# Intermediates kept in PSUM, VectorE's small operations in other forms, powers on GpSimd and a new order, in a four-stage transformer kernel

## What was changed

Intermediates of the mixer (`dt`, the biased convolutions, the decays) and of the rotary step stay in the PSUM bank that they came from, and are worked on in place; the bank is released by their last reader. Small VectorE operations get other forms: an addition of a constant becomes a sum over pairs whose second element holds the constant, a minimum a reduction over such pairs, products of a few elements single-element operations, a comparison and the product with the gate one operation over rows with a gap. The sigmoid gates take a power of 1/e, so that the negation is left out. Two exponentials (`rate` and the first of the softplus) go from ScalarE to GpSimd as powers of e. `yoff` goes ahead of `u2` and `yd`, `first3` ahead of `max0`, `first4` ahead of `second0`; the tables and the second part of `w2` are loaded through ScalarE's queue, the convolution's weights have a semaphore of their own and come ahead of the mixer's other loads. Steps 9 to 12 use silu, steps 45 and 46 tanh. All numbers of `AT` are new, and so is the order on all engines; only the ones of a few mixer tracks are shown.

```diff
-        MIX_ORDER = ["dt", "bc", "xc", "cum", "g", "seg0", "seg1", "u2", "yd", "yoff", "hnT", "my"]
-        PAIR_ORDER = ["project", "spread0", "spread1", "first0", "first1", "first2", "max0", "first3", "second0", "first4", "first5",
+        MIX_ORDER = ["dt", "bc", "xc", "cum", "g", "seg0", "seg1", "yoff", "u2", "yd", "hnT", "my"]
+        PAIR_ORDER = ["project", "spread0", "spread1", "first0", "first1", "first2", "first3", "max0", "first4", "second0", "first5",
                       "second1", "max1", "second2", "second3", "second4", "second5"]
 
...
+
+        def dt_part(q, n):
+            c = 2 * ST * HEADS * n
+            return ring_of(("dt", q))[:, c:c + ST * HEADS].rearrange("p (t h) -> p t h", t=ST)
 
...
 
+        def rotated(q):
+            return pair_of(q, "project")[:, :].rearrange("p (n k s) -> p n k s", n=2, k=2)
+
...
-            "mexp": [46.58, 74.59],
-            "myd": [58.42, 84.73],
-            "myoff": [59.44, 85.75],
+            "mpow": [49.96, 72.52],
+            "mexp": [52.34, 73.58],
+            "myd": [60.8, 82.34],
+            "myoff": [59.6, 81.14],
...
-        DVE_PLO = [q * NU + n for q in range(NSEQ) for n in (2, 5)]
+        DVE_PLO = [5, 11]
         DVE_PHI = []
 
-        TANH_TIMES = [(AT["mexp"][0], AT["gelu"][1] + 1.9), (AT["exp"][0] - 1.0, AT["exp"][-1])]
-        BY_TANH = [g for g in range(len(STEPS)) if any(a <= AT["act"][g] <= z for a, z in TANH_TIMES)]
+        BY_TANH = [42, 43, 44, 45, 46]
 
...
         def _(sp):
             sp.dma_start(x[:, 0:ST, :], x_dram[:, 0]).then_inc(x_loaded[0], 16)
+            load(sp, "wr0", wr["F0"], wr0_loaded)
             load(sp, "ident", ident, ident_loaded)
-            load(sp, "wr0", wr["F0"], wr0_loaded)
+            sp.dma_start(x[:, ST:2 * ST, :], x_dram[:, 1]).then_inc(x_loaded[1], 16)
             load_first(sp, "w1g", 1)
-            sp.dma_start(x[:, ST:2 * ST, :], x_dram[:, 1]).then_inc(x_loaded[1], 16)
             load_first(sp, "w1u", 1)
             load_first(sp, "w2", 0)
-            for n, dst in ROUTER:
-                load(sp, n, dst, router_loaded)
-            load_first(sp, "w2", 1)
+            load(sp, "convw", convw, conv_loaded)
+            load(sp, "win1", win1, conv_loaded)
             for n, dst in MIXER_LOADS:
                 load(sp, n, dst, mixer_loaded)
+            for n, dst in LATE_ROUTER:
+                load(sp, n, dst, late_router_loaded)
...
-                    w = 1 if kind == "F0" else 2
                     pool.wait_ge(S["e_power_in"], s + 1)
-                    pool.tensor_tensor(rpout[:, :, 0:w], euler[:, :, 0:w], rpin[:, :, 0:w], ALU.pow).then_inc(S["e_power_out"], 1)
+                    if kind == "F0":
+                        ins = pool.tensor_tensor(rpout[:, :, 0, 0], euler[:, :, 0], rpin[:, :], ALU.pow)
+                    else:
+                        ins = pool.tensor_tensor(rpout[:, :, :, 0], inverse_euler[:, :, :], rtop[:, :, 0:2], ALU.pow)
+                    ins.then_inc(S["e_power_out"], 1)
 
...
+            def step_powers(q):
+                yield AT["mpow"][q]
+                t = slice(q * ST, (q + 1) * ST)
+                pool.wait_ge(S["dtc_ready"], q + 1)
+                pool.tensor_tensor(de[:, t, :], euler[:, 0:1, 0:1].broadcast_to([P, ST, HEADS]), dtc[:, t, :], ALU.pow).then_inc(S["e_ready"], 1)
 
             def mixer_powers(q):
                 yield AT["hrstd"][q]
...
             load(act, "sel0", sel, sel_loaded)
+            for n, dst in ROUTER:
+                load(act, n, dst, router_loaded)
+            load_first(act, "w2", 1)
...
-                act.wait_ge(S["dtc_ready"], q + 1)
-                act.activation(de[:, t, :], dtc[:, t, :], ACT.Exp).then_inc(S["e_ready"], 1)
                 act.wait_ge(S["e_ready"], q + 1)
-                act.activation(sp_[:, t, :], de[:, t, :], ACT.Ln, bias=1.0).then_inc(S["sp_ready"], 1)
+                act.activation(dt_part(q, 1), de[:, t, :], ACT.Ln, bias=1.0).then_inc(S["sp_ready"], 1)
 
             def state_biased(q):
...
                     act.wait_ge(S["seg_ready"], ST * q + t + 1)
-                    act.activation(decay[q][:, t, :], ring_of((f"seg{t}", q))[:, :], ACT.Exp, scale=-1.0).then_inc(ring_sem((f"seg{t}", q)), 1)
+                    bank = ring_of((f"seg{t}", q))
+                    act.activation(bank, bank, ACT.Exp, scale=-1.0).then_inc(S["decay_ready"], 1)
 
             def state_copied(q):
                 yield AT["goff"][q]
...
-                dve.tensor_scalar(plus_eps[:, cols], out[:, cols, 1], EPS, None, ALU.add).then_inc(S[ready], 1)
 
             def rows():
...
-                    t = slice(q * ST, (q + 1) * ST)
                     dve.wait_ge(S["r_rstd_ready"], k + 1)
-                    dve.scalar_tensor_tensor(shift[:, t], mv[:, t, 0], -1.0, rstd[:, t], ALU.mult, ALU.mult).then_inc(S["r_shift_ready"], 1)
+                    for t in seq_tiles(q):
+                        ins = dve.tensor_scalar(shift[:, t:t + 1], mv[:, t, 0:1], rstd[:, t:t + 1], -1.0, ALU.mult, ALU.mult)
+                        if t % ST:
+                            ins.then_inc(S["r_shift_ready"], 1)
+                        else:
+                            ch.add(ins)
 
             def rows_low():
...
-                        dve.scalar_tensor_tensor(lg, ps, 1.0 / WSCALE, rb[:, :].unsqueeze(1).broadcast_to([P, ST, E1]), ALU.mult, ALU.add)\
+                        dve.scalar_tensor_tensor(rlim[:, :, :, 0], ps, 1.0 / WSCALE, rb[:, :].unsqueeze(1).broadcast_to([P, ST, E1]), ALU.mult, ALU.add)\
                            .then_inc(misc_sem(use), 1)
                         dve.drain()
-                        ch.link(dve.tensor_scalar(lg, lg, SATURATED, None, ALU.min))
+                        ch.link(dve.tensor_reduce(lg, rlim[:, :, :, :], AX, ALU.min))
                     for t in range(ST):
-                        ch.add(dve.max(rtop[:, t, :], lg[:, t, :]))
-                    ch.join()
+                        ins = dve.max(rtop[:, t, :], lg[:, t, :])
+                        if kind == "F1" and t == ST - 1:
+                            ins.then_inc(S["e_power_in"], 1)
+                        else:
+                            ch.add(ins)
                     if kind == "F0":
-                        dve.tensor_tensor(rpin[:, :, 0], rtop[:, :, 1], rtop[:, :, 0], ALU.subtract).then_inc(S["e_power_in"], 1)
+                        ch.join()
+                        for t in range(ST):
+                            ins = dve.tensor_scalar(rpin[:, t:t + 1], rtop[:, t, 1:2], rtop[:, t, 0:1], None, ALU.subtract)
+                            if t == ST - 1:
+                                ins.then_inc(S["e_power_in"], 1)
+                            else:
+                                ch.add(ins)
                     else:
-                        dve.tensor_scalar(rpin[:, :, :], rtop[:, :, 0:2], -1.0, None, ALU.mult).then_inc(S["e_power_in"], 1)
+                        dve.drain()
                     yield AT["index"][s]
                     if s == 0:
                         dve.wait_ge(router_loaded, ALL_ROUTER)
                     for t in range(ST):
                         ch.add(dve.max_index(rtopi[:, t, :], rtop[:, t, :], lg[:, t, :]))
                     ch.join()
-                    ch.link(dve.tensor_copy(rtopf[:, :, :], rtopi[:, :, 0:2]))
-                    eq = feq[:, q] if kind == "F0" else req
-                    if kind == "F0" and s >= NSEQ:
-                        dve.wait_ge(S["e_parts"], s - NSEQ + 1)
-                    for n in range(2):
-                        ch.add(dve.tensor_tensor(eq[:, n, :, :], experts[:, 0:ST, 0:e], rtopf[:, :, n:n + 1].broadcast_to([P, ST, e]), ALU.is_equal))
+                    ch.link(dve.tensor_reduce(rtopf[:, :, :], rtopi[:, :, 0:2].unsqueeze(3), AX, ALU.max))
                     yield AT["weights"][s]
                     dve.wait_ge(S["e_power_out"], s + 1)
                     if kind == "F0":
-                        gw = fgw[:, q]
-                        ch.link(dve.tensor_scalar(gw[:, :, 1], rpout[:, :, 0], 1.0, None, ALU.add))
-                        ch.link(dve.reciprocal(gw[:, :, 0], gw[:, :, 1]))
-                        dve.tensor_tensor(gw[:, :, 1], rpout[:, :, 0], gw[:, :, 0], ALU.mult).then_inc(S["e_weights"], 1)
-                        continue
-                    ch.link(dve.tensor_scalar(rgw[:, :, :], rpout[:, :, :], 2.0 * WSCALE ** 2, 2.0 * WSCALE ** 2, ALU.mult, ALU.add))
-                    ch.link(dve.reciprocal(rgw[:, :, :], rgw[:, :, :]))
-                    for n in range(2):
-                        ch.add(dve.tensor_tensor(req[:, n, :, :], req[:, n, :, :], rgw[:, :, n:n + 1].broadcast_to([P, ST, E1]), ALU.mult))
+                        ch.link(dve.tensor_reduce(rgw[:, :, 1], rpout[:, :, 0, :], AX, ALU.add))
+                        ch.link(dve.reciprocal(rgw[:, :, 0], rgw[:, :, 1]))
+                        for t in range(ST):
```

(137 more changed lines are left out.)

246 lines of the change are left out of this document (103 added, 143 removed), and 63 rows, old and new, of the table AT.

## What the kernel has to compute

```python
x = L0_attn_u
x = x + 0.5 * _L0_ffn_ref(_layernorm(x), ...)     # F0
x = x + _L0_attn_ref(_layernorm(x), ...)          # mixer (state space)
x = x + 0.5 * _L0_ffn_ref(_layernorm(x), ...)     # F0
x = x + 0.5 * _L1_ffn_ref(_layernorm(x), ...)     # F1
x = x + _L1_attn_ref(_layernorm(x), ...)          # attention
...
# the mixer
dt = log1p(exp(dt)); A_t = dt * -exp(A_log)
conv = conv1d(xBC, conv_w, 4 taps, causal) + conv_b
conv = maximum(conv, 0) + prelu_a * minimum(conv, 0)
Y = ssd(x, A_t, B, C)
h = gelu(u @ W_in2.T) * Y
out = (_layernorm(h) * ln_g + ln_b) @ W_in3.T
# gates of F0: softmax over the top two; of F1: sigmoid of the top two
```

## Where the time went without the edit

| | |
|---|---|
| time, median of 3 runs | 275.39 us (274.55 to 275.97) |
| profiled execution, its own time | 274.39 us |
| its span, slowest core (3) | 272.6 us; the eight cores 266.5 to 272.6 us |
| mean granted TensorE clock | 0.931 to 0.942 |
| TensorE busy | 222.8 us (82%), 2398 matmuls |
| VectorE busy | 185.0 us (68%), 492 instructions |
| ScalarE busy | 156.8 us (58%), 265 instructions |
| GpSimd busy | 133.8 us (49%), 152 instructions |
| DMA | 12.29 MB, nearly all in the first 50 us |

### Profiler output for the unedited kernel

One profiled execution on the slowest core, in us unless ns is written; L12 is line 12 of the kernel. 1 busy time (PEld: TensorE's weight loads), 2 busy tenths in 40 slices (PEclk: granted clock), 3 DMA queues, 4 the chain that ended last, 5 costly groups with the idle time before them and its releaser, 6 DMA issues. The chain is left out here.

```text
span 272.6 us, 6321 instructions; the slowest of 8 cores (266.5 to 272.6 us)
## 1 busy us (share of the span) xinstructions
PE 222.8 (82%) x2398; PEld 173.0 (63%) x2398; DVE 185.0 (68%) x492; ACT 156.8 (58%) x265; POOL 133.8 (49%) x152
## 2 busy tenths in 40 slices
PE   0489599799557979869999899988878885999893
PEld 0247377587446568748799587655655463998782
DVE  2476544869846778668867877884486597668663
ACT  3445479798627646545465464668513593765450
POOL 2133428865852336547656455165310385356553
PEclk9999799999959799999999999998695995999999
DMA  6879793000000001300000000000000000000000
GB/s 139 254 217 276 179 367 128 1 0 2 0 1 2 0 0 34 122 4 0 4 2 0 4 0 2 2 0 2 2 0 4 0 5 0 2 2 2 20 2 19
DMA packets 7022, 12.29 MB, mean 45 GB/s; under 512 B 2256, under 2 KB 5072, under 8 KB 6480
## 3 DMA queue, kind: packets, MB, share of 16 engines
q1 hardware_dynamic: 6560, 11.00, 13.0%
q10 hardware_dynamic: 432, 0.88, 1.3%
HBM read 11.62 MB, written 0.26 MB: 44 GB/s over the span
## 5 line engine op out<-in xcount | busy, mean ns | idle before, releaser
L652 POOL TENSOR_TENSOR work_mem<-work_mem 128x512 f16<-128x512 f32 (+1 forms) x60 | 67.9, 1133 | 64.6 <-ACT work_mem L802 64.5
L802 ACT ACTIVATE work_mem<-work_mem 128x512 f16<-128x512 f32 (+1 forms) x60 | 36.7, 612 | 32.8 <-DVE work_mem L1053 17.8
L793 ACT ACTIVATE work_mem<-set 128x512 f32<-128x512 f32 (+1 forms) x60 | 34.6, 577 | 22.8 <-PE set L1324 18.7
L1053 DVE TENSOR_TENSOR work_mem<-work_mem,set 128x512 f32<-128x512 f32 (+1 forms) x53 | 35.5, 670 | 17.0 <-PE set L1324 14.8
L1377 PE MATMUL bO<-w2F1hi,work_mem 128*128 128x128 f16 x288 | 27.9, 219 | 2.5 <-DVE x L1101 2.4
L706 POOL TENSOR_TENSOR seq_mem<-work_mem,seq_mem 128x1024 f16<-128x1024 f32 x8 | 17.2, 2147 | 17.2 <-ACT seq_mem L884 17.2
L1101 DVE SCALAR_TENSOR_TENSOR x<-bO,rgate,x 128x128 f32<-128x128 f32 x64 | 19.4, 344 | 5.8 <-PE bO L1377 5.7
L619 POOL TENSOR_TENSOR rstd<-vpe,neghalf 128x2 f32<-128x2 f32 x12 | 8.9, 739 | 27.8 <-DVE vpe L962 27.7
L1377 PEld LDWEIGHTS bO<-w2F1hi,work_mem 128*128 128x128 f16 x288 | 19.7, 98 | 4.3 <-DVE x L1101 3.3
L1072 DVE TENSOR_TENSOR work_mem<-work_mem,set 128x512 f32<-128x512 f32 (+1 forms) x24 | 15.4, 642 | 5.7 <-PE set L1359 4.9
L1377 PE MATMUL bO<-w2F0hi,work_mem 128*128 128x128 f16 x176 | 16.9, 219 | 1.9 <-POOL work_mem L652 1.4
(11 more groups left out here) (258 smaller groups left out, 590.0 us busy)
## 6 DMA issues: line engine op xcount, KB each, us to landing
conv_mem<-convw_dram SPq DMA_DIRECT2D x1, 2304.0 KB, 11.1
stage_mem<-w1g_dram SPq DMA_DIRECT2D x1, 1152.0 KB, 11.7
stage_mem<-w1u_dram SPq DMA_DIRECT2D x1, 1152.0 KB, 13.6
stage_mem<-w_dram SPq DMA_DIRECT2D x1, 1152.0 KB, 15.8
conv_mem<-spreadm_dram SPq DMA_DIRECT2D x1, 512.0 KB, 3.7
stage_mem<-w1g_dram SPq DMA_DIRECT2D x1, 448.0 KB, 8.8
stage_mem<-w1u_dram SPq DMA_DIRECT2D x1, 448.0 KB, 9.8
stage_mem<-w_dram SPq DMA_DIRECT2D x1, 448.0 KB, 6.5
```

The lines of the kernel that those rows point to most:

```text
L652: pool.tensor_tensor(ehh[1][:, g % HHDEEP, 0:w], eh[:, g % HDEEP, 0:w], ehh[0][:, g % HHDEEP, 0:w], ALU.subtract)\
L793: act.activation(eact[:, g % 2, 0:st.width], gate_bank[:, 0:st.width], func, scale=scale).then_inc(S["e_act_ready"], 1)
L802: act.activation(ehh[0][:, g % HHDEEP, 0:w], eh[:, g % HDEEP, 0:w], ACT.Copy).then_inc(S["e_hhi_ready"], 1)
L1053: return dve.tensor_tensor(dst, act_of(g), up, ALU.mult)
```

## A guess before measuring

TensorE was busy for 82% of the span, so time was to be won where it stands idle. Gains of 2 + 1.5 + 2 + 1.5 = 7 us took 275.4 to 268.4; forecast 268 us, range 262 to 274.

## Measured

Change in run time: -3.3%.

The changed kernel took 265.48 us (median of 10 runs) against 274.63 us for the kernel before (10 runs beside it): a ratio of 0.9673, 95% interval 0.9628 to 0.9719, 9 us or 3.3% faster. The profiled execution took 265.23 us; its cores spanned 257.7 to 263.3 us at a granted clock of 0.934 to 0.947.

A forecast was written before the change was run, and what follows sets the result against it.

The forecast's parts named there:

- Router: Sigmoid stages' routers: without the negation, with reductions and single-element operations, about 1 us per stage saved, mostly hidden; counted 2 us.
- nine operations after the power: Sigmoid router on VectorE: the new form's operations after the power, assumed to cost 0.12 to 0.18 us each.
- Start: Kernel start: taps no longer wait 2.9 us for the last mixer load, but loads fill this stretch; 1.5 us gained.
- Mixer: Hole at 70 to 80 us: off-diagonal product first and silu give back 2 of 6 idle TensorE microseconds.
- Attention: Hole at 220 to 230 us: first3 before the maxima, one 1.2 us subtraction per sequence to GpSimd; 1.5 us gained.
- The other side: Mixer and attention: longer-held PSUM banks and GpSimd's exponential cost 1 us more per sequence, order gains missing: 278 us; slower 0.13.

## Review

### Why the prediction was right, and where its terms were not

The forecast was 268 us within 262 to 274; 265.5 us was measured. Direction and range held. The terms of the sum did not hold one by one, and the cause of most of the gain, VectorE's waits for GpSimd, is in none of them. That the total came within 3 us is partly luck: the start missed one way and the expert stages and attention the other.

**Main cause.** The kernel became faster mainly because VectorE's small operations no longer wait for GpSimd. Before, many an operation with all its operands in SBUF, however small, stood until the GpSimd instruction beside it ended: 16.5 us per core, 0.5 us after. With only the old forms of the small operations put back in the changed kernel it took 275.5 us, all of the gain gone (one run). The new forms alone, in the kernel before, took the waits to 3.9 us and gave a ratio of 0.976 (0.956 to 0.996), most of the whole change's 0.967. The intermediates in PSUM remove further waits, but they pay only with the new order: with them alone put back into SBUF the changed kernel took 270.2 us, while in the old order the kernel with forms, PSUM intermediates, powers and loads spanned 267.9 us, more than the 263.2 us with the forms alone (ratios 0.988 and 0.976, whose intervals overlap).

**Router, forecast as 2 us, because the operations were called slow by their form and their saving mostly hidden behind matmuls.** The form matters, but it is not slow in itself: the same affine step took 161 to 164 ns in half of its executions and up to 1.77 us when GpSimd was in the middle of an instruction. A mean of 0.60 us hid that. The forecast also took the saving as mostly hidden, and that step failed: in the last-but-one expert stage the affine step (1.76 us) and the gate products (1.97 us) stood ahead of the VectorE operation that frees the bank for the next expert's gate matmul, and TensorE idled for 3.59 us in one piece. The forms outside the sigmoid gates belonged in the term as well: the two-element row shift was held by GpSimd for 2.5 us per core, the index cast for 1.4. All forms together were worth about 6.5 us alone and about 10 us within the whole. The forecast's count of nine operations after the power was short, too: there are eleven, and the four comparisons with the gate take 0.28 us each, not 0.12 to 0.18; this costs little, as none of them waits.

**Start, predicted 1.5 us of gain.** Wrong in sign. The wait of the convolution's taps for the last load is gone, but the mixer's first rows began at 43.5 instead of 41.8 us. The new order alone made it 3.6 us later, and the whole change in the old order only 0.4: the loss is the order's. On core 0 TensorE now waits 4.34 us ahead of the first gate transposition, 1.49 before; all five kernels in the new order have such a wait, of 3.1 us or more, and the profile shows nothing that it waits for.

**Mixer, predicted 2 us, as idle time given back by the new order in the hole at 70 to 80 us.** This step failed. From the start of the first sequence's mixer to that of the second F0 layer, core by core, the time went from 36.2 to 35.0 us, but TensorE's idle time in it stayed at 8.3 us: its wait for the mixer's normalised rows (2.8 us) went, and one of 6.4 us for the second sequence's input rows came. By itself the new order costs time here (39.6 us alone, 39.2 with the forms), and the intermediates in PSUM bring it back to 35.0. In the old order they bring nothing (34.5 us with the forms alone, 35.5 with the whole change in the old order). The forecast had written PSUM off, because the number of passes stays the same. It does, but a pass with an operand in PSUM does not wait for GpSimd: the two operations that make the convolved values took 0.87 us instead of 2.31.

**Attention, predicted 1.5 us.** The stretch from the second sequence's last attention rows to the last stage became 5.3 us shorter (37.4 to 32.1 us). With the forms alone it is 34.7, with the order alone 34.2, with both 32.3: each brings about 3 us, and here they nearly add up. The term was too small, because this stretch held the longest waits for GpSimd and the forecast looked for its gain in the order and in one subtraction moved.

**The other side, predicted 278 us from banks held longer.** Such a cost exists: with the whole change in the old order TensorE waited 2.9 us on core 0 for the pair of banks that the rotary step holds, and the kernel took 0.988 of the time before, where the changed kernel took 0.967. The new order avoids that wait. The forecast's own figure does not follow from its words: four times 1 us on 275.4 is 279.4 us. The new order alone, in the kernel before, made it 7 us slower; in the whole change it is worth 5.7 us. So the parts do not add.

The trace agrees in the main with a rule of the Trainium skill. The page "SBUF — State Buffer" of the Trainium skill, section "Who interferes with whom", says that a VectorE operation with two inputs in SBUF contends with a GpSimd operation that reads SBUF, and that one in a two-port mode contends with GpSimd. The same section of the Trainium skill says that whichever issues first has the shared ports for its whole instruction while the other blocks fully, and that `tensor_reduce` never contends on trn2. In this case the two-input gate products that were held ended 28 to 32 ns after GpSimd's instruction, and the reductions that replaced the index cast took 156 to 159 ns in all 64 executions, where the cast took up to 1031. The page "VectorE: DVE Perf Modes" of the Trainium skill, section "What auto-detection actually checks", has a one-source operation in a two-port mode when source and destination are in SBUF with outermost dimensions even or equal. The 4-element affine step was one and was held; its replacement by single elements took 142 to 155 ns in all 128 executions. The trace does not agree for GpSimd's powers: they read SBUF too, and beside them neither the cast (169 to 173 ns) nor the two-input comparison of 16 elements (166 to 177 ns in 32 executions) was held.

What stays open: forms and order together gave 0.993, the whole 0.967. Putting the intermediates in PSUM accounts for the step from 0.986 to 0.967; the 0.7% from 0.993 to 0.986, which would belong to the powers on GpSimd and the new loads, was not split, and the intervals of 0.993 and 0.986 touch. Why the new order brings the wait at the first gate transposition is not known. How much of each loss is the wait itself, and how much the lower granted clock in the same kernels, was not separated: with the intermediates back in SBUF the time at the lower level rose from 29.7 to 39.7 us.

### What to carry to other kernels

Where a group of small VectorE operations has a mean far above its fastest, look at the single durations beside GpSimd's timeline: if the long ones end with GpSimd's instructions, give them a reduction or single elements, even at the price of more instructions, or an operand in PSUM where the order leaves the bank free for it: in the old order the longer hold cost a wait of 2.9 us. Cost such a wait at the operation behind it that frees a bank, not by its share of the busy time. And test an order together with the operations that it was made for: alone it cost 2.5% here, with the other parts it was worth 2%.

### What the runs showed that I had not expected

- A power on GpSimd does not hold VectorE up. In the kernel before the index cast ran 38 times wholly beside one (0.7 to 1.0 us) and took 169 to 173 ns; in 16 executions it began during one of GpSimd's subtractions and took 647 to 1031 ns.
- The release is sharp: held operations of 2 to 16 elements ended 15 to 60 ns after GpSimd's instruction; one of 512 columns, held from its start, ended about 550 ns after.
- A power on GpSimd takes longer with more elements: 0.70 us for 2 per partition, 1.01 us for 4, 1.65 us for 8.
- Gates with rows and a gap (3 rows of 4) were never held: 275 to 288 ns in 112 executions beside GpSimd's subtractions, 273 to 281 ns in 16 without.
